# Moving the skip term and one batch's delta from GpSimd to ScalarE and adding transfers

**Trace summary.** How to read it: one execution, slowest core, us unless ns; L and a number is a source line. 1 busy time by engine, 2 the same in 40 slices (tenths; PEclk the granted TensorE clock), 3 DMA queues, 4 the chain that set the end, 5 groups by cost and what they waited for, 6 DMA issues and landing times. The chain is left out here.

```text
span 202.7 us, 2792 instructions
## 1 busy us (share of the span) xinstructions
PE 188.9 (93%) x874; PEld 147.0 (72%) x874; DVE 180.9 (89%) x265; ACT 94.2 (46%) x151; POOL 167.6 (83%) x121
## 2 busy tenths in 40 slices
PE   7799989799999999999999999999999999996983
PEld 2348767576878887787777878787887878775772
DVE  2889999999999799999989898989898989889952
ACT  2599864664267944434334334434352534433110
POOL 1145899998669689999999999999999999998500
PEclk9999999999999999999999999999999999999999
DMA  6916956575642968998867676684737384705033
GB/s 180 339 68 183 394 152 170 141 175 137 133 100 89 224 200 232 295 266 242 209 179 199 194 202 186 170 218 135 180 116 180 113 194 110 171 0 105 3 103 103
DMA packets 16921, 34.43 MB, mean 170 GB/s; under 512 B 1929, under 2 KB 4426, under 8 KB 16906
## 3 DMA queue, kind: packets, MB, share of 16 engines
q1 hardware_dynamic: 14202, 25.86, 40.5%
q0 software_dynamic: 2160, 7.87, 20.6%
q10 hardware_dynamic: 544, 0.52, 0.8%
HBM read 24.93 MB, written 1.18 MB: 129 GB/s over the span
## 5 line engine op out<-in xcount | busy, mean ns | idle before, releaser
L348 POOL TENSOR_TENSOR bx<-u,bb 128x1024 f32<-128x1024 f32 x31 | 86.6, 2795 | 0.0
L673 DVE TENSOR_TENSOR_SCAN ps<-ps,bx 128x512 f32<-128x512 f32 x64 | 78.3, 1223 | 5.6 <-POOL bx L348 5.6
L508 ACT ACTIVATE ps<-delta,A 128x512 f32<-128x512 f32 x64 | 44.3, 692 | 76.7 <-DVE hc L682 75.5
L862 PE MATMUL ps<-w_r,hid 128*128 128x256 f32 (+1 forms) x272 | 65.4, 384 | 5.5 <-POOL hid L362 4.5
L362 POOL TENSOR_TENSOR hid<-ag,qs 128x512 f32<-128x512 f32 (+1 forms) x33 | 55.9, 1695 | 9.5 <-DVE ag L702 9.5
L862 PEld LDWEIGHTS ps<-w_r,hid 128*128 128x128 f32 (+1 forms) x272 | 50.3, 190 | 18.5 <-issue 11.8
L818 PE MATMUL ps<-xh,wg_h 128*128 128x512 f32 x132 | 57.0, 432 | 1.6 <-POOL wg_l L329 0.7
L818 PE MATMUL ps<-xh,wg_l 128*128 128x512 f32 x132 | 52.2, 396 | 0.0
L818 PE MATMUL ps<-xl,wg_h 128*128 128x512 f32 x132 | 52.1, 395 | 0.0
L682 DVE TENSOR_TENSOR hc<-ps,cc 128x512 f32<-128x512 f32 x64 | 44.2, 691 | 2.4 <-PE ps L870 0.2
L329 POOL TENSOR_TENSOR wg_l<-w_r,wg_h 128x512 fp32r<-128x512 f32 (+1 forms) x17 | 26.1, 1534 | 10.7 <-ACT wg_h L454 9.4
(11 more groups left out here) (75 smaller groups left out, 95.9 us busy)
## 6 DMA issues: line engine op xcount, KB each, us to landing
bb<-rows SPq DMA_DIRECT2D x32, 256.0 KB, 4.0
cc<-rows SPq DMA_DIRECT2D x32, 256.0 KB, 4.0
hc<-hc POOLq DMA_DIRECT2D x15, 512.0 KB, 6.0
w_r<-w SPq DMA_DIRECT2D x17, 384.0 KB, 5.6
out<-xt SPq DMA_DIRECT2D x3, 256.0 KB, 2.2
xt<-x SPq DMA_DIRECT2D x1, 512.0 KB, 5.0
xt<-x SPq DMA_DIRECT2D x1, 256.0 KB, 3.2
xt<-x ACTq DMA_DIRECT2D x1, 256.0 KB, 3.6
```

Source lines behind the costliest of these rows:

```text
L348: pool.tensor_tensor(bx[:, s % 2, :, :], u[:, :, tokens(b)], bs[:, None, :].to_broadcast([P, KC, L]), ALU.mult).then_inc(bx_ready, KC)
L508: act.activation(ps[:, DA + kc, :], delta[:, kc, tokens(b)], ACT.Exp, scale=A[:, kc * N + n:kc * N + n + 1]).then_inc(dA_ready, 1)
L673: dve.tensor_tensor_scan(ps[:, DA + kc, :], ps[:, DA + kc, :], bx[:, s % 2, kc, :], 0.0, ALU.mult, ALU.add).then_inc(scanned, 1)
L862: last = pe.matmul(acc(b)[:, j, :], units(hid, k)[:, j * P:(j + 1) * P], w_r[0:rows_used, m % WS, 2 * KC * P:], start=first and j % 2 == 0 ...
```

**Old kernel.**

| what | value |
|---|---|
| time, median of 3 runs | 205.02 us (204.9 to 205.08) |
| time of the profiled execution | 204.88 us |
| its span in the trace | 202.7 us |
| PE busy | 188.9 us (93%) |
| DVE busy | 180.9 us (89%) |
| POOL busy | 167.6 us (83%) |
| ACT busy | 94.2 us (46%) |
| POOL `xn<-xn,dsk` (skip product) | x4, 6.9 us |
| POOL `xt<-xt,xn` (skip sum) | x4, 6.2 us |
| POOL `delta<-delta,soft` | x2, 2.8 us |
| POOL `u<-delta,xnT` | x2, 4.0 us |
| POOL issue of `hc<-hc` | x15, 18.0 us |

**Task.**

```python
def _L0_attn_ref(x, W_xproj, W_dt, b_dt, A_log, D):
    A = -jnp.exp(A_log)
    x_dbl = jnp.einsum('bld,kd->blk', x, W_xproj)
    delta, Bmat, Cmat = split(x_dbl)                 # 64, 16 and 16 columns
    delta = jax.nn.softplus(jnp.einsum('blr,dr->bld', delta, W_dt) + b_dt)
    deltaA = jnp.exp(delta[..., None] * A)
    BX = delta[..., None] * Bmat[:, :, None, :] * x[..., None]
    # for every token t: h = deltaA[t] * h + BX[t]; y[t] = sum over states n of h * Cmat[t]
    return y + D * x                                 # D * x is the skip term
...
xn = _layernorm(x, axis=-1)
x = x + _L0_attn_ref(xn, ...) + _L0_ffn_ref(xn, ...)  # ffn: 8 experts, top 2, and a shared one
```

**Modification.** The skip term is no longer made on GpSimd from `xn` and `xt`. ScalarE multiplies the transposed, normalised input `xnT` by D, which is now one scalar per partition, into the buffer `soft`, once per batch; an adding transfer issued by GpSimd adds it to `hc` of step 4 and of step 20, and the pair's addition of that step waits for it. Batch 1's `delta += soft` becomes an adding transfer, and its `u` one operation on 128x1024 in place of two on 128x512. The decays of step 16 and `take_z` wait for these transfers.

```diff
+SKIP = (4, N + 4)
...
-        dsk = sb("dsk", [P, H])
+        dsk = sb("dsk", [P, KC])
...
-            sp.dma_start(dsk[:, :], dskip[None, :].to_broadcast([P, H])).then_inc(dsk_in, 16)
+            sp.dma_start(dsk[:, :], dskip).then_inc(dsk_in, 16)
...
             def add_pair(p):
                 pool.wait_ge(hc_ready, KC * 2 * (p + 1))
+                if 2 * p in SKIP:
+                    pool.wait_ge(skip_in, 16 * (SKIP.index(2 * p) + 1))
                 pool.dma_start(hc[:, (2 * p + 1) % HS, :, :], hc[:, 2 * p % HS, :, :], accum_op=ALU.add)\
                     .then_inc(summed[p % 2], 16)
 
-            def add_delta(kc):
+            def add_delta():
                 pool.wait_ge(soft_ready, KC + 1)
                 pool.wait_ge(z_out, KC)
-                pool.tensor_tensor(delta[half(1, kc)], delta[half(1, kc)], soft[:, kc, :], ALU.add)\
-                    .then_inc(delta_ready, 1)
-
-            def make_u(kc):
-                pool.wait_ge(delta_ready, KC + kc + 1)
+                pool.dma_start(delta[:, :, tokens(1)], soft[:, :, :], accum_op=ALU.add).then_inc(delta_in, 16)
+
+            def make_u():
+                pool.wait_ge(delta_in, 16)
                 pool.wait_ge(xnT_act, NB)
-                pool.tensor_tensor(u[half(1, kc)], delta[half(1, kc)], xnT[half(1, kc)], ALU.mult).then_inc(u_ready, 1)
-
-            def skip_mul(i):
-                t = slice(2 * i, 2 * i + 2)
-                if i == 0:
-                    pool.wait_ge(dsk_in, 16)
-                    pool.wait_ge(xnT_ps, NB)
-                pool.tensor_tensor(xn[:, t, :], xn[:, t, :], dsk[:, None, :].to_broadcast([P, 2, H]), ALU.mult)\
-                    .then_inc(pool_chain, 1)
-
-            def skip_add(i):
-                t = slice(2 * i, 2 * i + 2)
-                pool.wait_ge(pool_chain, i + 1)
-                pool.tensor_tensor(xt[:, t, :], xt[:, t, :], xn[:, t, :], ALU.add).then_inc(skip_ready, 1)
+                pool.tensor_tensor(u[:, :, tokens(1)], delta[:, :, tokens(1)], xnT[:, :, tokens(1)], ALU.mult)\
+                    .then_inc(u_ready, KC)
+
+            def add_skip(b):
+                pool.wait_ge(skip_ready, b + 1)
+                pool.wait_ge(hc_ready, KC * (SKIP[b] + 1))
+                pool.dma_start(hc[:, SKIP[b] % HS, :, :], soft[:, :, :], accum_op=ALU.add).then_inc(skip_in, 16)
...
-                if k in (10, 11):
-                    add_delta(k - 10)
-                if k in (13, 15):
-                    make_u((k - 13) // 2)
+                if k == 9:
+                    add_delta()
+                if k == 11:
+                    make_u()
+                if k - 1 in SKIP:
+                    add_skip(SKIP.index(k - 1))
                 if k % 2 == 0 and k // 2 <= PAIRS:
                     add_pair(k // 2 - 1)
                 hidden(k)
-                if 17 <= k <= 31 and k % 2:
-                    i = (k - 17) // 4
-                    if k % 4 == 1:
-                        skip_mul(i)
-                    else:
-                        skip_add(i)
...
                 if kc == 0:
                     act.wait_ge(delta_ready, KC)
+                    act.wait_ge(skip_in, 16)
                 act.activation(soft[:, kc, :], ps[:, Z[1] + kc, :], ACT.Abs).then_inc(act_chain, 1)
...
+            def skip(b):
+                if b == 0:
+                    act.wait_ge(dsk_in, 16)
+                    act.wait_ge(xnT_dve, 1)
+                    act.wait_ge(xnT_act, 1)
+                    act.wait_ge(delta_ready, KC)
+                else:
+                    act.wait_ge(delta_in, 16)
+                for kc in range(KC):
+                    last = act.activation(soft[:, kc, :], xnT[half(b, kc)], ACT.Copy, scale=dsk[:, kc:kc + 1])
+                last.then_inc(skip_ready, 1)
...
-                if n == 0:
-                    act.wait_ge(delta_ready, KC * b + kc + 1)
+                if s == N:
+                    act.wait_ge(delta_in, 16)
+                elif s == 0:
+                    act.wait_ge(delta_ready, kc + 1)
...
                 if k < 4:
                     high_w(k + 3)
+                if k + 1 in SKIP:
+                    skip(SKIP.index(k + 1))
...
             def finish(b):
-                dve.wait_ge(skip_ready, 2 * NB)
                 dve.wait_ge(pair_done, N // 2 if b == 0 else PAIRS)
...
-        "dskip": f(L0_attn_D),
+        "dskip": f(L0_attn_D).reshape(KC, P).T,
```

More of the change, by code:

```diff
@@ L146, in build @@
         dve_chain = sem("dve_chain")
-        pool_chain = sem("pool_chain")
         act_chain = sem("act_chain")
@@ L166, in build @@
         delta_ready = sem("delta_ready")
+        delta_in = sem("delta_in")
         u_ready = sem("u_ready")
@@ L196, in build @@
         skip_ready = sem("skip_ready")
+        skip_in = sem("skip_in")
         y_final = sem("y_final")
```

**Outcome.** The kernel now needs 1.4% less time.

| | before | after |
|---|---|---|
| time, median of 4 runs | 204.98 us | 201.88 us (201.49 to 203.12) |
| ratio | | 0.9861 (95% interval 0.9845 to 0.9876) |
| profiled execution | 204.88 us | 201.49 us |
| its span | 202.7 us | 199.0 us |

The account below looks back on a forecast made before the run. GpSimd was taken to set the pace in the later state steps, with TensorE close behind. Skip work 2.8 us plus delta additions 0.3 less scalings 0.3 made 2.8 us, from 205.0 to 202.2 us, between 200.2 and 204.3.

Parts of the forecast that it names:

- TensorE takes over at once: Later state steps: GpSimd loses some 10.7 us of work, but TensorE limits two steps to about 10.15 us, from 10.55.
- The floor of 10.15: Two later state steps: 10.55 us less TensorE's 0.39 us wait before the down projection, about 10.15 us.
- the term of 0.4 us a pair: Seven pairs of steps that hold skip work: each falls 0.4 us, together 2.8 us.
- The delta part: Two delta additions taken off GpSimd, where TensorE is already nearly full: counted as 0.3 us gained.
- ScalarE's early scalings: Two early ones of four 128x512 scalings on ScalarE, which idles half of the time: may cost 0.3 us.
- The danger that was named: Pair's addition waits for skip transfer, holding products at both places; early scalings delay decays: 1.5 us each, 205.8 us; slower 0.11.
- the likeliest case: Whole kernel: 2.8 + 0.3 - 0.3 = 2.8 us saved, from 205.0 to about 202.2 us; faster 0.82.

**Why the prediction came out right, and which of its terms did not.**

Forecast were 202.2 us (200.2 to 204.3) from 205.0; measured were 201.88 us. Direction, cause and time were right. The single terms were not: three were too cautious, by 1.1, 0.8 and 0.3 us in the steps of the trace, and a wait that was only named as a danger took 1.25 us back. That the time came within 0.3 us of the forecast is therefore luck in part.

**The main cause: GpSimd's queue was the slowest part of the late steps, by 0.7 us in every two.** Before the change two steps took GpSimd 10.55 us without a gap, of which a skip operation took 1.25; without it GpSimd needs about 9.3, and VectorE, whose six operations then follow each other, sets 9.84 us. In eight late steps the scans came 0.58 to 0.71 us late because GpSimd's input `bx` did, and after the change in none of these: 5.31 us. This is the queue's time and not the other form of the skip term: with all of the change in place and idle operations of 1.00 us put where the skip operations had stood, the scans waited again, two steps took 10.28 us and the kernel took 203.65 us.

**"TensorE takes over at once", at 10.15 us for two steps: the next limit was close, but it was VectorE at 9.84 us, with TensorE right behind at 9.92.** After the change no scan waits for TensorE. The floor of 10.15 was 10.55 less an idle time of 0.39 us in front of the down projection. These rows of the kernel before show why that is too little (timeline, TensorE):

```profile
151.43 0.40 PE L818 MATMUL ps<-xh,wg_h 128*128 128x512 f32 x1
151.66 0.40 PE L818 MATMUL ps<-xl,wg_h 128*128 128x512 f32 x1
151.89 0.40 PE L818 MATMUL ps<-xh,wg_l 128*128 128x512 f32 x1
```

Each matmul is shown with 0.40 us, but the next starts 0.23 us after it. The down projection behind them starts at 152.68 us, and its row gives 0.39 us of idle time. That is counted from the end of the long record; counted from the next possible start, 151.89 + 0.23 = 152.12 us, the wait is 152.68 - 152.12 = 0.56 us. The 10.11 us of busy time in 10.50 are too long in the same way. So the term of 0.4 us a pair was mis-sized: 0.58 to 0.69 us came back in each of six pairs with skip work, 3.93 us, where seven times 0.4 = 2.8 had been set. That TensorE does stand right behind was shown by cutting two of VectorE's operations in half in sixteen steps: VectorE then waited for TensorE, two steps took 9.92 us, and the kernel took 200.59 us. With batch 1's skip transfer left out TensorE runs at the same 9.92 us without a wait, so it has nothing left to give.

The Trainium skill, "Trainium Kernel Development and Optimization", section "Performance Expectations", calls matmul busy time a bad metric for how close a kernel is to its limit, because matmuls are pipelined. The trace agrees: busy time said 10.11 us where TensorE can do the two steps in 9.92.

**The delta part was put at 0.3 us; alone it is worth 0.7.** With only batch 1's delta addition made a transfer and its `u` one product, the kernel took 204.25 us instead of 204.95. With the skip term moved as well, the same part is worth 1.09 us in the steps of the trace. The reasoning looked at the turns in which delta and `u` were made, where TensorE seemed full. But the work piled up on GpSimd's queue, and the scans waited later, 0.71 and 0.67 us in steps 15 and 17. Against that, the `u` product on 128x1024 holds the queue for 2.35 us (from 80.45 to 82.80 us after the change) in a turn where the delta addition had held it for 1.24, and step 13 comes 0.29 us later.

**ScalarE's early scalings were charged 0.3 us; they cost nothing.** Up to step 12 the steps of both kernels agree within 0.03 us, the one with the two early scalings among them (they start at 36.90 us); ScalarE was busy for 49% of the span.

**The danger that was named did occur, and cost time in one of two places.** It was that the skip transfer lands too late for the addition behind it. The sum of the likeliest case left it out, and its price does not add up: 1.5 us for each of two things on top of 202.2 us would be 205.2, of three 206.7, where 205.8 was written. The addition of the pair that contains batch 1's skip term waits on GpSimd's queue for the transfer issued a turn earlier. That took 7.75 us from its issue to the addition's start, with the landing after 7.2, against a step of 4.92; GpSimd stood still 1.81 us and step 23 took 6.86 us, 1.25 more than before. With batch 1's scaling and transfer left out that step took 4.92 us and the kernel 199.17 us. Batch 0's transfer has 7.0 us until the addition behind it starts, and GpSimd stands idle there too, for 2.02 us. But VectorE makes the router's choice in that turn, and its next scan starts within 0.1 us of its time before, so this costs nothing. Issuing batch 1's waiting addition behind the next products freed step 23, but most of the loss came back two steps later: TensorE, which needs the sum, waited for it, that step took 1.37 us longer, and the kernel took 201.08 us.

The Trainium skill, "DMA: Bandwidth & Descriptors", section "Anatomy of one DMA — SWDGE (gpsimd) path", says that DMA engines do not wait on semaphores and that the wait happens on the issuing sequencer. The trace agrees: the product and `bx` behind the addition were held with it, 1.81 us. The same section fits 2.0 us plus the bytes at 436 GB/s for a transfer, an estimate of 3.2 us for 512 KB, by which there would have been no wait; the adding transfers here landed after 5.8 to 6.8 us by the medians of the profile, batch 1's skip transfer after 7.2, and the measurement decides.

**The sum.** 3.93 us from six pairs and 1.09 us net from the delta turns (0.71 + 0.67 - 0.29), less 1.25 us at step 23, are 3.77 us; the last step's first scan came 3.71 us earlier. The forecast was 2.8 us. The medians differ by 3.1 us, since the profiled execution of the changed kernel was its fastest and the others took up to 203.12 us. Without batch 1's skip transfer four runs lay between 199.06 and 199.26 us. That the landing of this transfer varies between executions would explain the spread. In the traces of kernels that hold it, it landed after 6.7 to 8.0 us, and step 23 took 6.86 us with 7.2, 7.07 with 7.4 and 7.99 with 8.0; no kernel was traced in more than one execution, so for the spread this is not shown.

**What to carry to other kernels.**

When work leaves the slowest engine's queue, the gain is the distance to the next engine and not the work's length: here 1.25 us left in every two steps and 0.6 to 0.7 us came back. Take that distance from the starts of the next engine's instructions, not from its busy time or the idle time in front of a matmul, and count the steps that show a wait rather than the turns in which the work stands. An adding transfer takes little of the queue when it is issued (0.61 us), but an instruction that waits for it on that queue holds back everything behind it. So leave more steps between issue and use than the landing fills: here it was one step of 4.92 us for a landing of 7.2.

**What was not expected of the hardware.**

The idle operation, which subtracts a 128x512 tile from itself on GpSimd, held the queue 1.00 us; the skip's product and sum and the weight's subtraction, each of two different inputs, held it 1.22 to 1.27 us (`wg_l` from 146.64 to 147.86 us after the change). Adding transfers of the same 512 KB took from 4.5 to 9.3 us to land within the changed kernel, so one landing time is no figure to plan a wait by.
